# A two-layer attention and FFN kernel on eight cores: the jobs' places in the common order are exchanged for another set

## The diff under test

The keys in the table `PLACES` are replaced; nothing else is. The number of jobs, their instructions and their engines are as they were. Entries of the table that hold long lists are cut here, with the lists of `max`, `exp` and `pv` among them.

```diff
@@ PLACES = {
     ('warm_up',): (-64.15, -29.82),
-    ('ln_stat',): (-298.08, -85.58, -27.31, -27.27, 45.28, 57.07, 73.33, 89.13),
-    ('ln_in',): (-80.45, -76.06, -0.37, -0.36, 46.05, 59.62, 73.36, 90.96),
-    ('x_t',): (-63.92, -63.91, 0.67, 1.93, 51.16, 59.96, 80.02, 93.17),
-    ('qk',): (-48.28, -47.54, 2.03, 3.38, 52.02, 61.82, 82.95, 96.17),
-    ('swap',): (-320.02, -12.91, 3.41, 14.06, 51.78, 62.00, 84.61, 96.68),
-    ('rope',): (-53.67, -47.57, -21.12, -9.85, 52.91, 63.68, 84.15, 97.77),
-    ('rope_sum',): (-37.77, -34.62, -18.71, 17.78, 53.05, 62.84, 86.23, 101.11),
-    ('split_hi',): (-25.39, -22.26, 7.75, 21.66, 55.64, 67.84, 88.40, 99.54),
-    ('split_rest',): (-33.93, -33.92, -15.86, 12.64, 55.84, 64.24, 87.62, 102.17),
+    ('ln_stat',): (-341.05, -286.20, -72.49, -70.23, 45.10, 57.17, 74.31, 89.02),
+    ('ln_in',): (-266.80, -262.02, -7.73, -0.60, 46.15, 59.84, 75.92, 91.03),
+    ('x_t',): (-112.90, -85.49, 1.00, 1.01, 51.29, 59.73, 80.94, 93.27),
+    ('qk',): (-50.08, -48.02, 3.26, 5.42, 51.60, 61.03, 82.63, 96.29),
+    ('swap',): (-268.28, -103.79, 3.51, 14.02, 51.56, 61.07, 85.14, 97.16),
+    ('rope',): (-138.62, -117.10, -34.11, 1.13, 51.85, 61.49, 81.83, 95.78),
+    ('rope_sum',): (-117.96, -115.44, -13.59, 18.74, 53.77, 62.14, 83.19, 96.12),
+    ('split_hi',): (-62.68, -31.04, 7.10, 20.50, 56.39, 62.48, 88.74, 99.77),
+    ('split_rest',): (-103.57, -91.37, -2.48, 16.43, 55.35, 62.97, 85.18, 98.88),
...
-    ('split_mid',): (-32.30, -29.46, 14.48, 26.62, 57.06, 65.03, 90.95, 101.19),
-    ('split_lo',): (-28.97, -28.76, -4.88, 17.49, 56.42, 68.89, 91.55, 105.56),
+    ('split_mid',): (-84.08, -84.07, 15.90, 26.00, 56.55, 62.65, 90.44, 100.95),
+    ('split_lo',): (-78.60, -75.36, 6.62, 17.26, 55.63, 65.24, 92.72, 100.26),
...
-    ('pick', 1): (-10.76, -10.75),
-    ('pick', 0): (-16.07, -13.90),
+    ('pick', 1): (-28.10, -7.92),
+    ('pick', 0): (-11.82, -11.50),
...
-    ('max_t',): (4.77, 10.47, 14.30, 17.85, 21.51, 26.55, 28.54, 33.15, 38.42, 42.87, 46.04, 50.57, 55.00, 59.53,
...
+    ('max_t',): (5.31, 10.63, 14.31, 19.70, 23.14, 26.51, 28.42, 33.26, 40.16, 43.45, 45.36, 51.28, 55.05, 58.76,
...
-    ('v',): (-10.19, 3.74, 3.75, 6.83, 80.40, 80.94, 99.08, 110.31),
+    ('v',): (-15.17, -10.30, 4.19, 6.52, 79.88, 80.68, 83.61, 99.35),
...
-    ('clear',): (-33.22, -32.65),
+    ('clear',): (-78.59, -53.55),
...
-    ('part_out', 0): (None, None, -17.36, 23.10, 56.57, 62.32, 87.27, 101.55),
+    ('part_out', 0): (None, None, -129.44, -10.58, 56.43, 66.03, 89.50, 96.54),
...
-    ('o_t',): (27.75, 42.90, 59.57, 79.71, 103.09, 125.29, 136.25, 171.67),
-    ('attn_t',): (29.02, 43.95, 60.52, 80.36, 104.13, 127.69, 139.11, 187.88),
-    ('out',): (31.61, 44.80, 60.93, 80.56, 105.48, 128.24, 140.84, 197.24),
-    ('post_stat',): (31.65, 48.64, 60.97, 80.72, 106.97, 128.63, 162.42, 203.09),
-    ('ln_post',): (33.12, 49.42, 62.21, 82.67, 112.19, 131.69, 164.13, 206.12),
-    ('h_t',): (39.02, 51.94, 64.66, 84.34, 110.64, 133.28, 166.47, 243.95),
-    ('fc1', 0): (40.92, 54.25, 70.84, 86.95, 113.16, 134.95, 174.79, 267.71),
-    ('silu', 0): (40.66, 53.75, 67.50, 86.96, 112.38, 135.03, 180.22, 269.46),
-    ('fc1', 1): (41.00, 55.61, 72.63, 87.06, 120.92, 170.20, 234.41, 291.86),
-    ('silu', 1): (40.75, 55.95, 69.58, 88.08, 120.42, 177.39, 226.53, 300.44),
-    ('fc2', 0): (43.83, 56.48, 73.02, 88.69, 127.90, 188.35, 223.90, 350.25),
-    ('fc2', 1): (44.79, 56.59, 73.07, 88.84, 129.17, 238.71, 317.99, 364.48),
+    ('o_t',): (28.30, 42.80, 59.61, 79.63, 102.76, 125.24, 139.80, 183.58),
+    ('attn_t',): (29.05, 43.98, 61.02, 80.44, 104.31, 127.39, 145.02, 193.94),
+    ('out',): (31.61, 44.99, 61.46, 80.92, 105.38, 128.25, 152.55, 206.07),
+    ('post_stat',): (32.30, 49.00, 61.68, 81.19, 106.05, 129.04, 164.14, 207.37),
+    ('ln_post',): (35.01, 50.21, 62.41, 82.69, 106.24, 130.41, 175.56, 211.12),
+    ('h_t',): (37.98, 52.03, 66.57, 84.94, 111.14, 133.11, 167.18, 242.64),
+    ('fc1', 0): (40.46, 53.63, 71.34, 86.36, 113.17, 134.28, 187.14, 285.18),
+    ('silu', 0): (41.15, 53.68, 67.18, 87.23, 112.91, 133.89, 194.54, 276.83),
+    ('fc1', 1): (40.68, 55.77, 73.66, 86.93, 120.90, 175.63, 232.06, 303.58),
+    ('silu', 1): (41.16, 56.08, 69.13, 88.06, 121.00, 193.95, 213.61, 343.43),
+    ('fc2', 0): (43.83, 56.75, 73.83, 88.35, 127.89, 211.13, 238.96, 423.53),
+    ('fc2', 1): (44.89, 56.82, 74.13, 88.91, 129.00, 213.21, 366.43, 465.55),
...
```

More of the change, by code:

```diff
@@ L74 @@
     ('warm_up',): (-64.15, -29.82),
-    ('ln_stat',): (-298.08, -85.58, -27.31, -27.27, 45.28, 57.07, 73.33, 89.13),
-    ('ln_in',): (-80.45, -76.06, -0.37, -0.36, 46.05, 59.62, 73.36, 90.96),
-    ('x_t',): (-63.92, -63.91, 0.67, 1.93, 51.16, 59.96, 80.02, 93.17),
-    ('pick_tables',): (-67.57,),
-    ('qk',): (-48.28, -47.54, 2.03, 3.38, 52.02, 61.82, 82.95, 96.17),
-    ('swap',): (-320.02, -12.91, 3.41, 14.06, 51.78, 62.00, 84.61, 96.68),
-    ('rope',): (-53.67, -47.57, -21.12, -9.85, 52.91, 63.68, 84.15, 97.77),
@@ L82 @@
-    ('rope_sum',): (-37.77, -34.62, -18.71, 17.78, 53.05, 62.84, 86.23, 101.11),
-    ('split_hi',): (-25.39, -22.26, 7.75, 21.66, 55.64, 67.84, 88.40, 99.54),
-    ('split_rest',): (-33.93, -33.92, -15.86, 12.64, 55.84, 64.24, 87.62, 102.17),
-    ('first_parts',): (-298.04,),
-    ('split_mid',): (-32.30, -29.46, 14.48, 26.62, 57.06, 65.03, 90.95, 101.19),
-    ('split_lo',): (-28.97, -28.76, -4.88, 17.49, 56.42, 68.89, 91.55, 105.56),
-    ('other_parts',): (-289.42,),
-    ('stack',): (-260.19, -259.71, -122.87),
@@ L90 @@
-    ('prepare',): (-106.24,),
-    ('pick', 1): (-10.76, -10.75),
-    ('pick', 0): (-16.07, -13.90),
-    ('max',): (0.30, 1.30, 2.30, 3.30, 4.30, 5.30, 6.32, 7.30, 8.31, 9.30, 10.30, 11.32, 12.32, 13.30, 14.31, 15.30,
[9 rows of a table removed]
-    ('split_max',): (-22.83, -10.85, -10.52, -7.35, 1.43, 17.29, 18.51, 31.60, 38.25, 39.20, 42.86, 47.15, 50.11,
-        53.89, 60.77, 72.17, 80.39, 81.46, 87.16, 89.56, 92.84, 101.33, 106.12, 106.72, 112.36, 112.37, 124.15, 124.32,
-        125.92, 132.80, 144.75, 152.00),
-    ('clear',): (-33.22, -32.65),
@@ L107 @@
-    ('max_t',): (4.77, 10.47, 14.30, 17.85, 21.51, 26.55, 28.54, 33.15, 38.42, 42.87, 46.04, 50.57, 55.00, 59.53,
-        61.28, 71.72, 79.54, 84.64, 89.20, 92.64, 99.00, 102.20, 104.76, 110.90, 115.26, 116.18, 121.75, 127.07,
-        129.25, 132.74, 135.88, 139.59),
-    ('exp',): (8.81, 9.45, 11.41, 12.57, 15.23, 15.70, 16.21, 17.34, 18.46, 19.48, 20.32, 21.32, 22.43, 22.93, 24.31,
[8 rows of a table removed]
-    ('constants',): (-112.74, -70.54),
[9 rows of a table removed]
-    ('part_out', 0): (None, None, -17.36, 23.10, 56.57, 62.32, 87.27, 101.55),
@@ L137 @@
-    ('high_stack', 0): (None, 28.51, 77.54, 108.61),
-    ('attn_t',): (29.02, 43.95, 60.52, 80.36, 104.13, 127.69, 139.11, 187.88),
-    ('high_stack', 1): (None, 28.92, 78.74, 114.54),
-    ('out',): (31.61, 44.80, 60.93, 80.56, 105.48, 128.24, 140.84, 197.24),
-    ('high_stack', 2): (None, 39.37, 80.68, 118.99),
-    ('post_stat',): (31.65, 48.64, 60.97, 80.72, 106.97, 128.63, 162.42, 203.09),
-    ('ln_post',): (33.12, 49.42, 62.21, 82.67, 112.19, 131.69, 164.13, 206.12),
-    ('x2_base',): (39.33, 48.94, 72.71, 84.07, 122.29, 146.13, 187.93, 333.94),
@@ L152 @@
-    ('layer_weights',): (-44.59,),
+    ('ln_stat',): (-341.05, -286.20, -72.49, -70.23, 45.10, 57.17, 74.31, 89.02),
+    ('ln_in',): (-266.80, -262.02, -7.73, -0.60, 46.15, 59.84, 75.92, 91.03),
+    ('x_t',): (-112.90, -85.49, 1.00, 1.01, 51.29, 59.73, 80.94, 93.27),
+    ('pick_tables',): (-198.34,),
+    ('qk',): (-50.08, -48.02, 3.26, 5.42, 51.60, 61.03, 82.63, 96.29),
+    ('swap',): (-268.28, -103.79, 3.51, 14.02, 51.56, 61.07, 85.14, 97.16),
+    ('rope',): (-138.62, -117.10, -34.11, 1.13, 51.85, 61.49, 81.83, 95.78),
@@ new lines @@
+    ('rope_sum',): (-117.96, -115.44, -13.59, 18.74, 53.77, 62.14, 83.19, 96.12),
+    ('split_hi',): (-62.68, -31.04, 7.10, 20.50, 56.39, 62.48, 88.74, 99.77),
+    ('split_rest',): (-103.57, -91.37, -2.48, 16.43, 55.35, 62.97, 85.18, 98.88),
+    ('first_parts',): (-461.09,),
+    ('split_mid',): (-84.08, -84.07, 15.90, 26.00, 56.55, 62.65, 90.44, 100.95),
+    ('split_lo',): (-78.60, -75.36, 6.62, 17.26, 55.63, 65.24, 92.72, 100.26),
+    ('other_parts',): (-427.26,),
+    ('stack',): (-286.88, -286.87, -238.89),
@@ new lines @@
+    ('prepare',): (-258.48,),
+    ('pick', 1): (-28.10, -7.92),
+    ('pick', 0): (-11.82, -11.50),
+    ('max',): (0.30, 1.30, 2.31, 3.30, 4.30, 5.30, 6.32, 7.30, 8.31, 9.30, 10.30, 11.32, 12.32, 13.30, 14.32, 15.30,
[9 rows of a table added]
+    ('split_max',): (-35.08, -12.84, -10.90, 5.46, 9.12, 16.84, 20.37, 22.51, 41.95, 41.96, 45.06, 46.23, 49.32, 54.31,
+        60.01, 68.82, 76.05, 81.23, 82.08, 91.28, 95.14, 98.63, 100.56, 102.28, 107.47, 120.66, 120.67, 122.13, 123.45,
+        135.08, 141.76, 149.61),
+    ('clear',): (-78.59, -53.55),
@@ new lines @@
```

(28 more changed lines are left out.)

## The computation

```python
x = x + attn_a(layernorm(x))    # layer 0
x = x + ffn(layernorm(x))
x = x + attn_b(layernorm(x))    # layer 1, other weights
x = x + ffn(layernorm(x))

def attn(x):
    q, k, v = split(x @ qkv_w + qkv_b)           # to 16 heads
    q, k = apply_rotary(q), apply_rotary(k)
    weights = softmax(q @ k.T * 8 ** -0.5)
    return (weights @ v) @ out_w + out_b

def ffn(x):                                      # 128 -> 512 -> 128, int weights
    h = (x - mean) * rsqrt(var + 1e-5) * gamma + beta
    y = silu(h @ dequant(fc1_q, fc1_scales) + fc1_bias)
    return x + 0.5 * (y @ dequant(fc2_q, fc2_scales) + fc2_bias)
```

## Where the time went without the edit

| | before |
|---|---|
| median of 3 runs | 265.52 us (264.68 to 266.24) |
| profiled execution | 264.89 us, slowest core's span 263.1 us |
| spans of the 8 cores | 259.6 to 263.1 us |
| PE (TensorE) busy | 236.4 us (90%) |
| DVE (vector engine) busy | 210.2 us (80%) |
| ACT (ScalarE) busy | 188.3 us (72%) |
| POOL (GpSimd) busy | 128.8 us (49%) |
| mean granted TensorE clock, slowest core | 0.974 |

### One profiled run, no edit

One profiled execution on the slowest core, in us unless ns is written; L12 is line 12 of the kernel. 1 busy time (PEld: TensorE's weight loads), 2 busy tenths in 40 slices (PEclk: granted clock), 3 DMA queues, 4 the chain that ended last, 5 costly groups with the idle time before them and its releaser, 6 DMA issues.

```text
span 263.1 us, 6471 instructions; the slowest of 8 cores (259.6 to 263.1 us)
## 1 busy us (share of the span) xinstructions
PE 236.4 (90%) x2352; PEld 120.3 (46%) x2352; DVE 210.2 (80%) x323; ACT 188.3 (72%) x369; POOL 128.8 (49%) x278
## 2 busy tenths in 40 slices
PE   0898688999998999997999999899899999997996
PEld 0644422334435635743463554344343554542686
DVE  3499799979998997998469999999999788762163
ACT  1624267798887788877856767887988888989631
POOL 4102635884335479666563597182626114426242
PEclk9999955999999999999999999999999999999999
DMA  5525746337302000125530303546003000000001
GB/s 123 140 74 144 227 131 178 107 94 212 81 4 83 1 4 2 33 83 153 161 105 1 82 2 92 156 106 169 10 1 86 4 1 24 5 1 4 1 13 50
DMA packets 32231, 19.40 MB, mean 74 GB/s; under 512 B 1732, under 2 KB 31560, under 8 KB 32200
## 3 DMA queue, kind: packets, MB, share of 16 engines
q1 hardware_dynamic: 32008, 18.92, 26.5%
q10 hardware_dynamic: 192, 0.07, 0.1%
HBM read 11.05 MB, written 7.67 MB: 71 GB/s over the span
## 4 chain that ended last, share of the span: by engine, by line
PE 63%; DVE 14%; issue 6%; ACT 5%; POOL 5%; DMA 5%; SPq 1%; ACTq 0%; POOLq 0%; DVEq 0%
PE o_bank L707 19%; PE act_bank L688 12%; PE vec_bank L675 11%; DVE neg_max L951 8%; PE vec_bank L832 5%; PE act_bank L823 4%; ACT probs L848 4%; PE act_bank L646 2%; PE vec_bank L774 2%; DMA qk_stack<-qk_dram 2%; DMA qk_dram<-parts 2%; DMA x_all<-in_x 1%; PE vec_bank L805 1%; PE act_bank L774 1%; PE act_bank L818 1%
## 5 line engine op out<-in xcount | busy, mean ns | idle before, releaser
L848 ACT ACTIVATE probs<-act_bank 128x512 f32<-128x512 f32 x256 | 139.1, 596 | 29.8 <-PE act_bank L688 20.9
L951 DVE TENSOR_REDUCE neg_max<-vec_bank 128x2 f32<-128x1024 f32 x128 | 150.9, 1215 | 8.8 <-PE vec_bank L675 8.2
L707 PE MATMUL o_bank<-probs,v_sb 128*32 128x256 f32 x1024 | 75.8, 390 | 0.0
L688 PE MATMUL act_bank<-qk_stack 64*128 64x256 bf16 x512 | 52.0, 279 | 6.6 <-ACT probs L848 5.3
L675 PE MATMUL vec_bank<-qk_stack 64*128 64x512 bf16 x256 | 51.7, 403 | 5.0 <-DVE neg_max L951 2.8
L688 PEld LDWEIGHTS act_bank<-qk_stack 64*128 64x128 bf16 x512 | 19.8, 95 | 35.1 <-ACT probs L848 24.4
L707 PEld LDWEIGHTS o_bank<-probs,v_sb 128*32 128x32 f32 x1024 | 23.9, 109 | 25.9 <-issue 13.3
L1153 POOL CAST max_parts<-neg_max 128x8 bf16<-128x8 f32 x32 | 6.1, 191 | 60.1 <-DVE neg_max L951 59.8
L675 PEld LDWEIGHTS vec_bank<-qk_stack 64*128 64x128 bf16 x256 | 12.5, 94 | 38.2 <-issue 20.1
L1000 DVE SCALAR_TENSOR_TENSOR act_sb<-fc_t,act_bank 128x512 f32<-128x512 f32 x16 | 11.0, 686 | 10.3 <-ACT fc_t L921 10.2
L823 PEld LDWEIGHTS act_bank<-hT,ints 128*128 128x128 f32 x128 | 16.8, 192 | 1.3 <-ACT hT L915 0.8
(11 more groups left out here) (100 smaller groups left out, 276.8 us busy)
## 6 DMA issues: line engine op xcount, KB each, us to landing
qk_stack<-qk_dram SPq DMA_DIRECT2D x10, 512.0 KB, 5.2
qk_dram<-parts SPq DMA_DIRECT2D x20, 192.0 KB, 2.4
qk_stack<-qk_dram SPq DMA_DIRECT2D x4, 384.0 KB, 3.7
qk_dram<-parts SPq DMA_DIRECT2D x12, 128.0 KB, 2.2
qk_dram<-parts SPq DMA_DIRECT2D x3, 288.0 KB, 4.3
rows_sb<-in_row_t SPq DMA_DIRECT2D x1, 704.0 KB
trig<-in_trig_t SPq DMA_DIRECT2D x2, 256.0 KB, 5.0
qk_stack<-qk_dram SPq DMA_DIRECT2D x2, 256.0 KB, 4.8
```

Source lines behind the costliest of these rows:

```text
L688: mm = nc.tensor.matmul(banks[s][:, a * HT:(a + 1) * HT], k_stack[item % 2][rows, 2 * g + a, kc * P:(kc + 1) * P], q_stack[item % 2][rows, ...
L707: mm = nc.tensor.matmul(o_bank[32 * j:32 * j + 32, HT * pair:HT * pair + HT], v_sb[item % 2][:, kc, col:col + VCOLS], probs[:, e % PBUF, s ...
L848: nc.scalar.activation(probs[:, u % PBUF, s].rearrange("p a n -> p (a n)"), act_bank[n % ACT_RING][:, :], ACT.Exp, scale=SCALE).then_inc(a ...
L951: nc.vector.tensor_reduce(neg_max[:, n % 2, qt, :, a], vec_bank[:, first:first + 2, :], AX_X, ALU.max, negate=True).then_inc(vec_read, 1)
```

## Timing with the edit

Change in run time: -0.86%.

The kernel with the new places takes 262.56 us (median of 5 runs, 262.42 to 263.60), against 264.69 us for the kernel before, measured in 5 runs (264.59 to 266.24). The ratio is 0.9914, with a 95% interval of 0.9888 to 0.9939: 0.9% faster. Medians here are over all executions of a kernel, while the ratios leave out those in which the cores of a die ran at a lower granted clock and took longer. The profiled execution took 262.77 us; the spans of its cores are 258.2 to 261.0 us.

The account below looks back on a forecast made before the run. The prediction took TensorE to set the pace over most of the span. It summed 265.52 before, 0 for the head and 0.3 for the tail to 265.8, took 265.6 with a little regained from waits; range 263.3 to 267.4.

Parts of the forecast that it names:

- no change as the likeliest case: Whole kernel: time stays within 0.5% of the kernel before, chance 0.47; slower had 0.25.
- the middle is a shuffle of positions: Between 50 and 245 us: TensorE nearly full, no instruction added or removed; a little regained from waits, 265.8 to 265.6.
- counter case: Middle: new places fill waits and shorten the half clock, giving back 2 us, time 263.4; chance of faster 0.28.
- The half clock: TensorE's clock at 0.50 from 34 to 46 us: would come again, since its idle before the load stays.
- The head: Start of kernel: second rope sum ends some 0.35 us sooner, but v tile clearing moves between ScalarE's casts; gain about 0.
- The tail: End of kernel: three fc2 blocks and one fc1 (3.8 us, against 2.9) precede the last transpose; loss 0.3 to 0.4 us.

## Review

### Why the prediction was wrong

The prediction was 265.6 us, in a range of 263.3 to 267.4, with no change as the likeliest case. Measured were 262.56 us against 264.69, a ratio of 0.9914 (0.9888 to 0.9939). Of the 3.0 us between 265.6 and 262.56, 0.8 is the kernel before itself, which stood at 265.52 in 3 runs when the prediction was made and at 264.69 in 5.

**The main cause.** The gain is made in one passage, where the last work of layer 0 and the first of layer 1 run together: from the 57th to the 65th maximum the mean of the 8 cores fell from 26.47 to 24.57 us, while the stretches up to there (109.67 and 109.53) and from there to the 113th exponential job (87.54 and 87.54) stood still. TensorE's gaps of over 0.15 us in it fell from 2.59 to 1.37 us. The rest is not work put off: from the end of the 57th maximum to the scores of the 65th TensorE does the same matmuls in both kernels (104 of them for pv), but by the profile they keep it busy for 21.97 us before and 21.35 after. Most of that difference is six transpositions of maxima, which add 0.69 us between other matmuls before and 0.28 where they run among those of pv. Only the new places of 72 jobs of the passage and two stores, put into the kernel before, give 263.12 us against 265.09; the old places of the 91 jobs of that passage, put into the kernel after, give 264.89, as before. That is shown. Within the passage it is the order as a whole: on the compute engines, and on the DMA queue with it, since the same kernel with the seven stores and loads of the stacks in their old places took 265.85 us against 265.09, a ratio of 1.0012 (0.9985 to 1.0038), no faster than before. There TensorE waited up to 2.65 us for the rows of one set of maxima, and four cores ran 3.4 us at half clock behind that wait.

**The step that failed: "the middle is a shuffle of positions".** The prediction took the waits of the middle as one sum, 4.9 us for exponentials, and gave back 0.2 us of it (265.8 to 265.6); the middle gave 1.9. After the change that sum is 6.5 us on the slowest core, and the kernel is faster all the same: this kind of wait was not where the time lay. In the passage there were waits of other kinds, 1.18 us on every core for a normalisation and 0.54 us on their mean ahead of the 65th maximum, and after the change neither is left. The waits of that stretch alone would have shown them; the prediction looked at the head and the tail closely, and at 180 us between them in one line. Its counter case, that the new places fill waits in the middle, is the one that came, at 263.4 us with 2 us given back; it was given too small a chance. The half clock, which that case wanted shorter, did get shorter (8.7 us against 11.9 on the mean of the cores), but had no part in the gain: with the 91 jobs put into the kernel before, it took 263.24 us with 13.5 us at half clock.

**A theory that looked like the cause and is not.** Before, the two vector instructions of that normalisation took 1.33 and 1.30 us beside GpSimd's rope products, against 0.59 for both after. Holding GpSimd's rope back until they were done removed the stretch and gave 264.64 us against 264.94, a ratio of 0.9989 (0.9969 to 1.0008). Of the 1.2 us that TensorE had waited for it, 0.8 came back at once as a wait for exponentials. Moving twelve jobs, so that the rope and split chain of half 5 also stands ahead of that normalisation, gave 264.20 us, a ratio of 0.9980 (0.9962 to 0.9997), with two waits of 0.83 and 0.75 us for exponentials in the passage. A visible stall in a full passage is worth what the next wait leaves of it.

**The head: right in its result.** The prediction had the earlier first sum cancelled by the clearing of the v tile between the casts. After, as a mean of the 8 cores, the first cast starts at 13.38 and the clearing takes 13.91 to 15.91 (forecast was a start near 14.5), and the second cast waits for it and ends at 16.44 instead of 16.19. The first maximum from a loaded stack starts at 28.74 instead of 28.58.

**The tail: right.** Forecast was a loss of 0.3 to 0.4 us from the three fc2 blocks and the fc1 ahead of the last transposition. From the 113th exponential job to the end it measured 38.25 against 37.98, a loss of 0.27. Every kernel with the old tail had 37.95 to 37.98 there, the one with the new tail and the old passage 38.26.

So the sum is -0.14 before the passage, -1.90 in it, 0 behind it and +0.27 at the end: -1.77 us on the mean of the cores' spans (261.65 to 259.89, rounded), and -2.13 on the time of the slowest core. Still open is how the 1.9 us divide among the jobs of the passage. Parts of the new order on their own gave 0.5 us or lost: the exponentials, pv and max_t jobs alone cost 5.3 us. Nor is it known which of the seven stores and loads must move with the rest.

### What to carry to other kernels

Where several engines follow one common order, read the waits by stage, and look first where two stages overlap: there one reordering can be worth more than all of head and tail, and the long mean says nothing of it. Don't price a stall by its length; remove it alone and see which wait takes its place, since here 1.2 us of waiting taken away gave 0.3, not clear of the noise. Move an order as a set, the DMA queue's with it: here compute engines with the new order and a queue with the old one gave back all of the gain, because on six of eight cores a small load that the scores need had to wait for a large one, and the time is that of the slowest core.

### What the runs showed of the hardware

The vector engine's TENSOR_SCALAR from SBUF to SBUF (128x128, fp32), 0.59 us for two when alone, lasted 2.55 us for two when it started at 120.60 on core 2, just behind a GpSimd TENSOR_TENSOR of 1.28 us that had started at 120.57; on all 8 cores the two took 1.32 to 1.33 and 1.30 us beside GpSimd's two of 1.26 to 1.28. The Trainium skill, "SBUF — State Buffer", section "Who interferes with whom", says that such an instruction in a 2-port mode and a GpSimd instruction share a port pair, and that whichever comes second is blocked for the whole of the other. The trace agrees, in the length (1.33 and 1.30 beside 1.28 and 1.27) and in the order of starts; the run with the rope held back agrees too, with the two at 0.59 us and the rope products still at 1.27 and 1.28.

In the kernel whose compute jobs had the new places of the passage and whose DMA queue had the old ones, the scores that need the load of a set of maxima (8 KB) started 5.1 us after its issue, 2.65 of them spent waiting for it, when two stack loads of 512 KB each had begun to be issued 2.7 us earlier on the same queue; with the stores and loads in new places too there were 5.3 us between them, and the scores started 2.6 us after the issue without any wait. With the old queue order they started on all 8 cores within 0.5 us of the landing of the second large load, 13.6 to 16.1 us after the 57th maximum, though the 8 KB had been issued at 10.9 on each. How long the small load took went with what was in flight ahead of it, as its size was the same.

With the old queue order the granted clock of TensorE fell to 0.50 for 3.4 us behind such a wait on four cores (waits of 1.83, 2.07, 2.07 and 2.65 us), and did not on two others (1.88 and 2.23 us). A wait that ends in half clock costs more than its length: the passage took 27.57 us on a core with 1.83 us and half clock, 26.20 us on one with 1.88 us and none.
